# A language-model tower on one core: the experts' indirect transfers without bounds checks

## The edit

The operands `bounds_check` and `oob_is_err` are left out of the experts' 64 gathers and 64 accumulating stores. The row numbers, the transfers, their sizes, their order and all waits are the same. The embedding's 128 gathers keep their checks.

```diff
                     nc.gpsimd.indirect_dma_start(
                         out=xg[:, x, c, :], out_offset=None, in_=xrow,
-                        in_offset=bass.IndirectOffsetOnAxis(ap=rows_all[:, e, c:c + 1], axis=0),
-                        bounds_check=NTOK + CAP - 1, oob_is_err=False).then_inc(xg_in[x], 16)
+                        in_offset=bass.IndirectOffsetOnAxis(ap=rows_all[:, e, c:c + 1], axis=0)).then_inc(xg_in[x], 16)
...
                     nc.gpsimd.indirect_dma_start(
                         out=out, out_offset=bass.IndirectOffsetOnAxis(ap=rows_all[:, e, c:c + 1], axis=0),
-                        in_=eo[:, p, c, :], in_offset=None, bounds_check=NTOK + CAP - 1, oob_is_err=True,
-                        compute_op=ALU.add).then_inc(added[p], 16)
+                        in_=eo[:, p, c, :], in_offset=None, compute_op=ALU.add).then_inc(added[p], 16)
```

## The computation

```python
x = layernorm(h).reshape(4096, 256)
probs = softmax(x @ gate_weight.T)             # 32 experts
topw, topi = top_k(probs, 8); topw /= topw.sum(-1, keepdims=True)
pos = position of each token within its expert   # capacity 256, later ones are dropped
buf = zeros((32, 256, 256)).at[flat_e, pos].set(flat_x, mode='drop')
gate, up = split(einsum('ech,efh->ecf', buf, gate_up_proj))    # F = 192 each
eo = einsum('ecf,ehf->ech', silu(gate) * up, down_proj)
out = h + sum over a token's experts of topw * eo[e, pos]
```

## Where the time went without the edit

| what | value |
| --- | --- |
| time, median of 3 | 651.21 us |
| profiled execution, its own time | 653.57 us |
| its span in the trace | 651.6 us |
| busy over the span: TensorE, VectorE, ScalarE, GpSimd | 577.8, 483.8, 412.8, 381.2 us |
| busy in 440 to 620 us: TensorE, VectorE, ScalarE, GpSimd | 162.70, 113.61, 90.53, 138.50 us |
| granted clock and DMA share in 440 to 620 us | 0.98, 0.76 |
| stores' wait for the add before, 440 to 640 us | 15.9 us in 11 waits, longest 3.0 us |
| checked gathers of the embedding (line 456, unchanged) | 128, 1053 ns each |

### One profiled run, no edit

How to read it: one execution, slowest core, us unless ns; L and a number is a source line. 1 busy time by engine, 2 the same in 40 slices (tenths; PEclk the granted TensorE clock), 3 DMA queues, 4 the chain that set the end, 5 groups by cost and what they waited for, 6 DMA issues and landing times.

```text
span 651.6 us, 17101 instructions
## 1 busy us (share of the span) xinstructions
PE 577.8 (89%) x5132; PEld 503.9 (77%) x5132; DVE 483.8 (74%) x1686; ACT 412.8 (63%) x1187; POOL 381.2 (59%) x430
## 2 busy tenths in 40 slices
PE   5699999999999999999999974399989889898970
PEld 5688888888888888888788853399878777787860
DVE  6178899989999999999899985667766656566430
ACT  0168888888888888888788872255545454455430
POOL 5664464656565565646465110447777777778763
PEclk9899999999999999999999997599989999899995
DMA  4300001010100101010101011348768768777743
GB/s 106 109 2 10 29 19 37 20 35 19 33 21 19 36 19 36 18 36 18 34 20 33 24 36 56 106 115 175 178 159 182 161 162 175 157 168 171 160 65 40
DMA packets 54463, 48.85 MB, mean 75 GB/s; under 512 B 13847, under 2 KB 52122, under 8 KB 54428
## 3 DMA queue, kind: packets, MB, share of 16 engines
q0 software_dynamic: 16896, 18.07, 16.4%
q1 hardware_dynamic: 37532, 30.35, 15.7%
HBM read 35.60 MB, written 17.86 MB: 82 GB/s over the span
## 4 chain that ended last, share of the span: by engine, by line
PE 14%; issue 14%; POOL 12%; DMA 7%; ACT 3%; DVE 3%; POOLq 1%; DVEq 0%; ACTq 0%
DMA out_dram<-eo,rows_all 6%; POOL out_dram L516 6%; POOL xg L505 5%; PE bank L1253 2%; DMA xg<-xrow,rows_all 1%; PE bank L1061 1%; ACT sc L535 1%; PE bank L1087 1%; POOL emb L456 1%; PE bank L1069 1%; PE bank L1222 1%; PE bank L1263 1%; PE bank L1042 1%; PE bank L1130 1%; PE bank L1264 1%
## 5 line engine op out<-in xcount | busy, mean ns | idle before, releaser
L535 ACT ACTIVATE sc<-sc,mn 128x128 f32<-128x128 f32 x512 | 160.2, 394 | 1.7 <-DVE mn L714 1.7
L456 POOL DMA_INDIRECT emb<-in_L_tok_emb_dram,idx x128 | 134.8, 1053 | 39.0 <-issue 35.6
L516 POOL DMA_INDIRECT out_dram<-eo,rows_all x64 | 102.3, 1599 | 49.1 <-DMA out_dram<-eo,rows_all 18.8
L542 ACT COPY pT<-bank 128x512 f32<-128x512 f32 x128 | 74.7, 585 | 30.5 <-PE bank L1061 28.8
L708 DVE TENSOR_TENSOR sc<-bank,bias_neg 128x512 f32<-128x512 f32 x128 | 83.6, 673 | 13.0 <-PE bank L1042 11.0
L465 POOL TENSOR_TENSOR rs<-ve,minus_half 128x1 f32<-128x1 f32 x32 | 17.5, 548 | 120.8 <-DVE ve L721 120.8
L505 POOL DMA_INDIRECT xg<-xrow,rows_all x64 | 67.7, 1058 | 31.2 <-issue 18.6
L714 DVE TENSOR_REDUCE mn<-sc 128x4 f32<-128x512 f32 x128 | 83.2, 668 | 0.0
L1061 PE MATMUL bank<-ident,sc 128*128 128x128 f32 x512 | 73.2, 276 | 0.6 <-ACT sc L535 0.5
L622 ACT ACTIVATE eo<-bank,wcol 128x256 f32<-128x256 f32 x64 | 26.9, 471 | 65.9 <-DMA out_dram<-eo,rows_all 47.0
L1061 PEld LDWEIGHTS bank<-ident,sc 128*128 128x128 f32 x512 | 57.2, 141 | 11.5 <-issue 10.3
(11 more groups left out here) (165 smaller groups left out, 1485.2 us busy)
## 6 DMA issues: line engine op xcount, KB each, us to landing
gu<-_L_ffn_gate_up_proj_dram SPq DMA_DIRECT2D x32, 256.0 KB
dn<-in_L_ffn_down_proj_dram SPq DMA_DIRECT2D x32, 192.0 KB, 3.3
xrow<-xr SPq DMA_DIRECT2D x32, 144.0 KB, 1.8
gu<-_L_ffn_gate_up_proj_dram SPq DMA_DIRECT2D x64, 64.0 KB
out_dram<-h SPq DMA_DIRECT2D x32, 128.0 KB, 1.8
emb<-in_L_tok_emb_dram,idx POOLq DMA_INDIRECT x128, 2.3
xg<-xrow,rows_all POOLq DMA_INDIRECT x64
out_dram<-eo,rows_all POOLq DMA_INDIRECT x64
```

Source lines behind the costliest of these rows:

```text
L456: nc.gpsimd.indirect_dma_start(out=emb[:, p, STARTS[n]:STARTS[n] + WIDTHS[n]], out_offset=None, in_=EMBS[n], in_offset=bass.IndirectOffset ...
L516: nc.gpsimd.indirect_dma_start(out=out, out_offset=bass.IndirectOffsetOnAxis(ap=rows_all[:, e, c:c + 1], axis=0), in_=eo[:, p, c, :], in_o ...
L535: last = nc.scalar.activation(sc[:, p, c, j, :], sc[:, p, c, j, :], ACT.Exp, bias=mn[:, p, c, j:j + 1], scale=-1.0)
L542: nc.scalar.copy(pT[:, c, :, :], probT_ps[c][:].rearrange("p (j s) -> p j s", j=HC)).then_inc(probT_copied, 1)
```

## Timing with the edit

Faster: a run takes 1.5% less time than it did.

The changed kernel takes 644.38 us (median of 4 runs, 641.65 to 646.29) beside 652.11 us of the kernel before in the same runs: a ratio of 0.9846, 95% interval 0.9808 to 0.9884. By the ratio that is 1.5% less time, clear of noise; the quotient of the two medians is 0.988, 7.7 us less. The span in the trace fell from 651.6 to 644.0 us, by 7.6 us.

What follows compares the result with a forecast made beforehand. The prediction took GpSimd to bound the last third, with TensorE next some 17 us further down. Stores bring 2 us, gathers and gaps about 3 us: 651.2 - 5 = 646 us, range 634 to 653.

Steps and rivals of the forecast that it cites:

- a shorter store counts in full, with 0.03 us off each of 64: Experts in the kernel's last third: each saving on a store counts 64 times; a guessed 0.03 us each gives 2 us.
- about 3 us for gathers and gaps together: Last third, GpSimd: shorter gathers and shorter gaps before instructions were to bring about 3 us beyond the stores' 2 us.
- the bound's operand may have to be set up in the gaps: GpSimd's gaps of 0.30 to 0.41 us before stores and gathers may hold the bound's setup; the change could shorten them.
- the 6.42 us from one landing wait to the next: Kernel's end, no gathers left: the chain of adds still takes 6.42 us per add, against 6.65 us with gathers.
- GpSimd sets the pace at 6.65 us per expert: Last third: GpSimd fills 6.65 us from one expert's first add to the next with two stores, two gathers and gaps.
- shorter gathers can win at most 28 x 0.23 = 6 us: The 28 experts with gathers behind them: each add waits for the landing before it, so gathers win at most 6 us.
- the difference of 0.54 us between store and gather might be the check: 64 stores: if the error check made the 0.54 us, they would bring 35 us, cut by TensorE to about 17 us.
- gathers issued earlier might lengthen the landings and make the kernel slower: Gather packets ahead of the adds' landing: 0.3 us more on each of 28 landings gives about 659 us; slower 0.07.

## Afterwards

### Why the prediction was right in its number and wrong in its reasons

**The main cause.** Most of the gain comes from where the wait for the add before stands, and none that shows from the check. With every check kept but the bound written into a register once, the kernel took 0.9878 of the time before (646.91 beside 654.24 us), as without bounds on the stores alone (0.9861). With no bound at all but the wait for the landing put on an instruction of its own, 0.75 us passed from landing to store, an expert took 6.92 us in the profiled execution, the longest of ten (6.91 before, 6.64 in the changed kernel), and the time was 0.9948. So a third of the gain stayed by the ratios, two fifths by the medians; where it comes from is open.

The Trainium skill tells the same order in "Perfetto Trace Analysis", section "DMA Instruction — SWDGE (GPSIMD)": the sequencer decodes such an instruction and pushes it into a wait queue, and the semaphore wait takes place there. In the section "Sequencer-only Instruction (DRAIN, etc)" of the same page of the Trainium skill the sequencer itself waits and fetches the next instruction only afterwards. The trace agrees with both: 0.27 us from landing to store where the store waits, 0.75 to 0.78 us where an instruction ahead of it does. The push into the queue has no record of its own in the trace. The register writes ahead of the first and of the second transfer of a pair have, and they stand 0.50 to 0.54 us apart, also where the engine is busy and nothing is waited for. That this time is decoding and push is inferred from those rows and from the exchange of the waits.

**The terms of the sum.**

- That a shorter store counts in full, with 0.03 us off each of 64: the step that failed. The store's instruction did not shorten (1599 to 1607 ns). What fell was the idle time before it, which the prediction lumped with "gaps" at about 3 us for gathers and gaps together. The kernel with the checks kept and the bound written once sizes it. The mean time from the end of an add to the next add fell from 3.40 to 3.18 us over the 28 experts with gathers behind them, and from 2.97 to 2.54 us over the last 3: 28 x 0.22 + 3 x 0.43 = 7.5 us, beside 7.3 us by the medians and 6.7 us by the spans of the two traces.
- That the bound's operand may have to be set up in the gaps: right about the operand, and wrong about the place. The write is hidden while GpSimd is busy with the transfer before (0.30 us between two stores, with it and without), and shows only where a store waits for a landing. The chain before already had it, as a sequencer piece of 0.03 us with 0.50 us behind it, within the 6.42 us from one landing wait to the next that the prediction took whole.
- That GpSimd sets the pace at 6.65 us per expert, against 6.42 us without gathers, so that shorter gathers can win at most 28 x 0.23 = 6 us: the 6.65 us were read from one expert whose add waited for no landing. The mean of the 28 was 6.91 us, which would have made the bound 28 x 0.49 = 14 us, and the waits for landings in that mean are what the change shortened. The gathers themselves won nothing. With only the gathers unchecked they were 53 ns shorter and the kernel took 1.0015 of the time before: the gathers' 3.4 us of busy time came back as 3.9 us more idle time before the stores, so the adds waited for landings that came no sooner. Whether they add anything once the stores are quicker (0.9846 beside 0.9861) is within the intervals and stays open.
- That the difference of 0.54 us between store and gather might be the check: it is not. Stores took 1.60 to 1.61 us with a check and without.
- That gathers issued earlier might lengthen the landings and make the kernel slower: not seen. With the gathers alone unchecked the mean time from the end of an add to the next add was 3.40 us, as before.

So that 646 us came close to 644.38 us is luck: the sum had 2 us for shorter stores, which do not exist, and about 3 us for gathers and gaps, where the kernel before lost some 7 us by a late start behind landings. The prediction gave faster 0.50 and same 0.43. A change of 1.5% is under the 2% from which it is called faster, so it came out the same; the prediction's own 646 us, 0.8% down, lay there too and did not fit the larger chance.

### What to carry to other kernels

Where an engine waits for a landing on the path that sets the end, look at what stands between that event and the instruction that it releases: here a small sequencer piece with half a microsecond of "issue" behind it meant that another instruction carried the wait. Let the wait that comes last sit on the transfer itself, by writing operands such as a bound into registers once, ahead of the loop, and by the order of the waits: in this program the wait written first was the one that the transfer carried. A check need not be given up for it. A shorter instruction ahead of such a wait won nothing here: gathers shorter by 53 ns each left the time at 1.0015.

### What the runs showed that was not expected

An instruction of 0.02 to 0.03 us cost half a microsecond by carrying a wait in the store's place: 0.75 to 0.78 us from landing to store with it, 0.27 us without. And the order of two waits written one after the other, for the same two events, moved the time from 0.9846 to 0.9948 of the kernel before. A gather of 128 rows took 1048 to 1058 ns with its check and 992 to 1005 ns without; an accumulating store took 1.60 to 1.61 us either way.
